# A new order at the seam between a scan loop and an attention stage

### What does this kernel compute?

```python
def ssm(x):                                   # _L0_attn_ref
    gate, xBC, dt = split(x @ in_proj_w.T)
    x, B, C = split(silu(causal_conv4(xBC) + conv_b))
    y = ssd_scan(x, B, C, D, dt) * silu(gate)
    y = y.reshape(..., 8, 1024)
    y = y * rsqrt(mean(y * y, -1) + 1e-5)     # one root per token and group
    return (y.reshape(..., 8192) * norm_w) @ out_proj_w.T
def xattn(x, ctx):                            # _L0_xattn_ref
    f = rmsnorm(ctx, fn_w)
    q, k = rmsnorm(x @ Wq.T + bq, qn_w), rmsnorm(f @ Wk.T + bk, kn_w)
    return softmax(q @ k.T / sqrt(512)) @ f
def ffn(x):                                   # _L0_ffn_ref, W = sc[g_idx] * (w4 - (z4[g_idx] + 1))
    g, u = split(x @ W_gu)
    return (silu(g) * u) @ W_down
x = layernorm(x + ssm(x)); x = layernorm(x + xattn(x, ctx)); x = layernorm(x + ffn(x))
```

### What does the change do?

At the loop's end VectorE gets a written-out order (`finish`), the last scan writes `bank_gate`, ScalarE squares the last tile before it scales it, and GpSimd adds one more tile to the collected squares, so that two products per row tile are left of three. The sums stand before the last quarter of the output product of tile 6. The indices are loaded to tiles of their own in the attention block and the tables made there. Two of four key subtractions go to GpSimd, within the loop's end. In the attention, GpSimd adds the squares of the queries, TensorE sums one product per row tile instead of four, and several instructions of VectorE, ScalarE, GpSimd and TensorE change places.

```diff
 last_squares (PE):
-                pe.wait_ge(S["sq_sum"], 8 * GROUPS - 2)
+                pe.wait_ge(S["sq_sum"], 8 * GROUPS - 1)
-                    for n, part in enumerate((sqa[:], sq[:, 0, :], sq[:, 1, :])):
+                    for n, part in enumerate((sqa[:], sq[:, 1, :])):
 finish (PE):
                     scan(last, 6)
                     transpose_x(last, 7)
-                    out_project(last, 5, (0, 1, 2))
+                    out_project(last, 5, range(TT))
                 if j == 1:
-                    scan(last, 7)
-                    out_project(last, 5, (3,))
-                    out_project(last, 6, range(TT))
+                    pe.wait_ge(S["gate_s"], 8 * GROUPS)
+                    scan(last, 7, bank_gate)
+                    out_project(last, 6, (0, 1, 2))
+                    last_squares()
+                    out_project(last, 6, (3,))
                 if j == 2:
-                    out_project(last, 7, (0,)).then_inc(ln_s["acc"], 1)
-                    last_squares()
-                    for tt in range(1, TT):
+                    for tt in range(TT):
                         out_project(last, 7, (tt,)).then_inc(ln_s["acc"], 1)
 DVE:
+            def finish():
+                last, n = GROUPS - 1, 8 * GROUPS
+                take_tokens(n - 2, 6)
+                silu(n - 1, 7)
+                split_y(n - 3, 5)
+                scores(last, 7)
+                take_tokens(n - 1, 7)
+                gate_y(n - 2, 6)
+                split_y(n - 2, 6)
+                gate_y(n - 1, 7, bank_gate)
+                halve(GROUPS, 1)
+                take_sums(last)
+                split_y(n - 1, 7)
...
-            for n in range(3):
-                one_hot(nc, dve, t["hot"], raw, gate_th, "gu", 4, n)
-            take_sums(GROUPS - 1)
-            one_hot(nc, dve, t["hot"], raw, gate_th, "dn", 10, 0)
...
-            one_hot(nc, dve, t["hot"], raw, gate_th, "dn", 10, 1)
             normalize_in(nc, dve, ln_s, out_acc, ln, 0)
-            one_hot(nc, dve, t["hot"], raw, gate_th, "dn", 10, 2)
 POOL:
+                if isinstance(g, int) and p == 8 * GROUPS:
+                    low_key(0)
...
             root(GROUPS - 1)
+            low_key(1)
             root_in(nc, pool, ln_s, ln, t["neg_half"], 0)
 attention, PE:
             def sum_queries(b):
-                pe.wait_ge(S["ssq"], KT * b + KT)
+                pe.wait_ge(S["sq_add"], (KT - 1) * (b + 1))
                 pe.wait_ge(S["q_lo"], KT * b + 1)
                 for t in range(2):
-                    for d in range(KT):
-                        ins = nc.tensor.matmul(bank_sums(b)[:, 2 * t:2 * t + 2], sq[:, d, t * P:t * P + P], ones2[:],
-                                               start=(d == 0), stop=(d == KT - 1))
+                    ins = nc.tensor.matmul(bank_sums(b)[:, 2 * t:2 * t + 2], sq[:, 0, t * P:t * P + P], ones2[:],
+                                           start=True, stop=True)
...
-            sum_queries(0)
             score(0)
+            sum_queries(0)
             score(1)
...
             attend(0)
+            pe.wait_ge(S["q_lo"], 2 * KT)
+            pe.wait_ge(hot["gu"][2], 3)
+            gather_part(0)
+            attend(1)
             sum_queries(1)
-            attend(1)
-            pe.wait_ge(S["q_lo"], 2 * KT)
-            gather_part(0)
+            gather_part(1)
             score(2)
             transpose_y(0)
-            gather_part(1)
             score(3)
 attention, DVE:
             normalize_sum(1)
             add_group_of(nc, S, x, banks, rstd, x, 2)
+            normalize_in(nc, dve, S, x, ln, 1)
             low_x(0)
-            normalize_in(nc, dve, S, x, ln, 1)
...
+            for n in range(3):
+                one_hot(nc, dve, hot, idx["gu"], at_idx["gu"], "gu", 4, n)
             mean(0)
...
             maximum(1)
+            for n in range(3):
+                one_hot(nc, dve, hot, idx["dn"], at_idx["dn"], "dn", 10, n)
             for d in range(KT - 1):
                 low_query(1, d)
 attention, POOL:
+            def add_queries(b):
+                for d in range(1, KT):
+                    pool.wait_ge(S["ssq"], KT * b + d + 1)
+                    reach(pool, S["sq_add"], (KT - 1) * b + d - 1)
+                    nc.gpsimd.tensor_tensor(sq[:, 0, :], sq[:, 0, :], sq[:, d, :], ALU.add).then_inc(S["sq_add"], 1)
...
-            split_low(0, 1, 2, 3)
+            add_queries(0)
             query_root(0)
-            split_low(4, 5, 6, 7)
-            query_root(1)
+            split_low(0, 1, 2, 3, 4, 5, 6, 7)
+            add_queries(1)
             split_low(8, 9)
             row_root(0)
+            query_root(1)
             row_root(1)
             split_low(10, 11)
```

More of the change, by code:

```diff
@@ L679, in main_loop @@
     rstd, ln, ln_s = t["rstd"], t["ln"], t["ln_s"]
-    names = ("k_hi ld_idx rows mask gate_th gate_s x_th x_silu tr x_tok ex sc y_mm y_a y_g y_hi y_lo "
+    names = ("k_hi rows mask gate_th gate_s x_th x_silu tr x_tok ex sc y_mm y_a y_g y_hi y_lo "
              "y_sq sq_sum o_hi o_lo o_mm ss_mm ms rstd acc_out").split()
@@ L740, in _ @@
             load_w(GROUPS, 1)
-            for m in ("gu", "dn"):
-                sp.dma_start(t["hot"][m][1][:], dram[f"group_{m}"]).then_inc(S["ld_idx"], 16)
             for j in range(3):
                 load_o(*lag(GROUPS, j, 3))
[L745 to L749, removed]
         @block.tensor
@@ L758, in project, with scan @@
                 return ins
-            def scan(g, j):
+            def scan(g, j, bank=bank_y):
                 n = 8 * g + j
@@ L771, in scan @@
                             ins = nc.tensor.matmul(
-                                bank_y[64 * h:64 * h + 64, b * SEQ + s * P:(b + 1) * SEQ],
+                                bank[64 * h:64 * h + 64, b * SEQ + s * P:(b + 1) * SEQ],
                                 x_tok[:, j % 2, 2 * b + s, 64 * h:64 * h + 64],
@@ L804, in last_squares @@
             def last_squares():
[L806 removed]
+                pe.wait_ge(S["sq_sum"], 8 * GROUPS - 1)
                 pe.wait_ge(S["y_sq"], 8 * GROUPS)
[L808 removed]
+                pe.wait_ge(S["y_g"], 8 * GROUPS - 1)
                 for tt in range(TT):
                     ts = slice(tt * P, tt * P + P)
[L811 removed]
+                    for n, part in enumerate((sqa[:], sq[:, 1, :])):
                         ins = nc.tensor.matmul(bank_y[:, 2 * tt:2 * tt + 2], part[:, ts], t["ones2"][:], start=(n == 0),
[L813 removed]
+                                               stop=(n == 1))
                 ins.then_inc(S["ss_mm"], 1)
@@ L892, in tanh_x, with scale_y, square_y @@
                 nc.scalar.activation(bank_x[:], v[:, j % 2, :], ACT.Tanh).then_inc(S["x_th"], 1)
+            def scale_y(m, oj):
+                reach(act, S["y_g"], m + 1)
+                reach(act, S["o_mm"], m - 1)
+                nc.scalar.activation(y_hi[:, oj % 2, :], yg[:, oj % 2, :], ACT.Copy,
+                                     scale=norm_w[:, bass.ds(m, 1)]).then_inc(S["y_hi"], 1)
+            def square_y(m, oj):
+                reach(act, S["y_g"], m + 1)
+                reach(act, S["sq_sum"], m if oj == 2 else m - 1)
+                nc.scalar.activation(sq[:, oj % 2, :], yg[:, oj % 2, :], ACT.Square).then_inc(S["y_sq"], 1)
             def step(g, j, A, T, U, O):
@@ L899, in step @@
                     m = 8 * og + oj
[L900 to L906, removed]
+                    if isinstance(g, int) and m == 8 * GROUPS - 1:
+                        square_y(m, oj)
+                        scale_y(m, oj)
+                    else:
+                        scale_y(m, oj)
+                        square_y(m, oj)
                 if U:
@@ L913, in step @@
                     nc.scalar.activation(o_hi[:, uj % 2, :], raw_o[:, uj % 2, :], ACT.Copy).then_inc(S["o_hi"], 1)
+                if isinstance(g, int) and p == 8 * GROUPS:
+                    act.wait_ge(S["x_mm"], 8 * GROUPS)
+                    for kt in range(KT):
+                        nc.scalar.activation(x_hi[:, kt, :], t["k_t"][:, kt, 0:CTX], ACT.Copy).then_inc(S["k_hi"], 1)
                 if ahead:
@@ L937, in _ @@
             steps(act, step)
-            act.wait_ge(S["x_mm"], 8 * GROUPS)
-            for kt in range(KT):
-                nc.scalar.activation(x_hi[:, kt, :], t["k_t"][:, kt, 0:CTX], ACT.Copy).then_inc(S["k_hi"], 1)
         @block.vector
@@ L997, in add_group, with split_y, gate_y @@
                                                    op0=ALU.mult, op1=ALU.add).then_inc(S["acc_out"], 1)
+            def split_y(m, kj):
+                reach(dve, S["y_hi"], m + 1)
+                reach(dve, S["o_mm"], m - 1)
+                nc.vector.scalar_tensor_tensor(out=y_lo[:, kj % 2, :], in0=yg[:, kj % 2, :],
+                                               scalar=norm_w[:, bass.ds(m, 1)],
+                                               in1=y_hi[:, kj % 2, :].bitcast(F32), op0=ALU.mult,
```

(137 more changed lines are left out.)

### What did one profiled run look like?

How to read it: one execution, slowest core, us unless ns; L and a number is a source line. 1 busy time by engine, 2 the same in 40 slices (tenths; PEclk the granted TensorE clock), 3 DMA queues, 4 the chain that set the end, 5 groups by cost and what they waited for, 6 DMA issues and landing times. The chain is left out here.

```text
span 973.4 us, 16941 instructions
## 1 busy us (share of the span) xinstructions
PE 921.8 (95%) x4958; PEld 723.0 (74%) x4958; DVE 820.6 (84%) x1187; ACT 608.6 (63%) x1201; POOL 333.3 (34%) x295
## 2 busy tenths in 40 slices
PE   6899789999999999999999999999999869889996
PEld 5787667777777777777777777777777658667774
DVE  5998678889888888988888898899889875878885
ACT  6766577776776877777677777767767535222222
POOL 1331122432432433333333422422423334434543
PEclk9999989999999999999999999999999979999998
DMA  8631244444444345445345345345445120400001
GB/s 282 237 131 29 87 131 160 164 156 156 144 157 161 135 155 168 129 154 169 129 154 169 129 152 171 129 147 175 131 155 173 54 64 1 117 1 1 1 1 44
DMA packets 99176, 121.80 MB, mean 125 GB/s; under 512 B 8535, under 2 KB 75135, under 8 KB 99005
## 3 DMA queue, kind: packets, MB, share of 16 engines
q1 hardware_dynamic: 99133, 121.27, 38.4%
HBM read 119.81 MB, written 1.44 MB: 125 GB/s over the span
## 5 line engine op out<-in xcount | busy, mean ns | idle before, releaser
L41 PE MATMUL bank<-x_hi,w_hi 128*128 128x512 f32 x580 | 230.5, 397 | 16.0 <-DVE x_lo L445 7.3
L644 DVE SCALAR_TENSOR_TENSOR m_v<-bank,conv_w,m_v 128x510 f32<-128x510 f32 (+2 forms) x240 | 178.9, 746 | 62.0 <-ACT m_v L928 43.2
L41 PE MATMUL bank<-x_lo,w_hi 128*128 128x512 f32 x580 | 228.0, 393 | 0.0
L41 PE MATMUL bank<-x_hi,w_lo 128*128 128x512 f32 x580 | 227.9, 393 | 0.0
L1088 POOL TENSOR_TENSOR m_o_lo<-m_raw_o,m_o_hi 128x512 fp32r<-128x512 f32 x64 | 82.0, 1281 | 415.0 <-DVE m_y_lo L1031 408.3
L41 PEld LDWEIGHTS bank<-x_hi,w_hi 128*128 128x128 f32 x580 | 110.3, 190 | 40.6 <-DVE x_lo L445 7.3
L884 ACT ACTIVATE m_ex<-csb,ncs_tok 128x256 f32<-128x256 f32 x256 | 128.1, 500 | 16.0 <-DVE m_sc L958 15.7
L41 PEld LDWEIGHTS bank<-x_hi,w_lo 128*128 128x128 f32 x580 | 110.2, 190 | 23.5
L41 PEld LDWEIGHTS bank<-x_lo,w_hi 128*128 128x128 f32 x580 | 110.5, 191 | 22.3
L958 DVE TENSOR_TENSOR m_sc<-m_ex,cb 128x1536 f32<-128x1536 f32 x64 | 112.5, 1759 | 4.0 <-ACT m_ex L886 4.0
L41 PE MATMUL bank<-m_o_hi,m_y_hi 128*128 128x512 f32 x256 | 106.2, 415 | 1.6 <-DVE m_y_lo L1031 1.6
(11 more groups left out here) (226 smaller groups left out, 1666.6 us busy)
## 6 DMA issues: line engine op xcount, KB each, us to landing
raw_main<-in_w_main SPq DMA_DIRECT2D x66, 512.0 KB, 5.9
csb<-cs_rows SPq DMA_DIRECT2D x64, 512.0 KB, 3.7
csb<-cs_rows SPq DMA_DIRECT2D x64, 256.0 KB, 5.2
m_raw_o<-in_w_out SPq DMA_DIRECT2D x64, 256.0 KB, 5.9
raw<-in_w_side SPq DMA_DIRECT2D x17, 256.0 KB, 3.7
xt<-in_ctx_t SPq DMA_DIRECT2D x8, 256.0 KB, 4.3
k_t<-in_q_dn SPq DMA_DIRECT2D x8, 256.0 KB
feat<-in_ctx_tok SPq DMA_DIRECT2D x2, 768.0 KB, 8.6
```

Source lines behind the costliest of these rows:

```text
L41: ins = nc.tensor.matmul(out, w, x, start=first and n == 0, stop=last and n == len(pairs) - 1, skip_group_check=extra)
L644: return nc.vector.scalar_tensor_tensor(out=v3[:, :, k:], in0=p3[:, :, 0:SEQ - k], scalar=w, in1=v3[:, :, k:], op0=ALU.mult, op1=ALU.add)
```

### How fast was the old version?

| | before |
|---|---|
| median of 3 runs | 975.59 us (973.49 to 977.58) |
| the profiled execution's own time | 975.14 us |
| its span in the profile | 973.4 us |
| TensorE (PE) busy | 921.8 us, 95% |
| VectorE (DVE) busy | 820.6 us, 84% |
| ScalarE (ACT) busy | 608.6 us, 63% |
| GpSimd (POOL) busy | 333.3 us, 34% |

### What happened to the run time?

| | before | after |
|---|---|---|
| median | 975.06 us of 4 runs (973.49 to 977.58) | 969.05 us of 4 runs (967.70 to 969.46) |
| the profiled execution | 975.14 us, span 973.4 us | 969.28 us, span 966.4 us |

What follows compares the result with a forecast made beforehand. TensorE, busy 95% of the span, was taken as the bound, with gains only between the loops. About 6 us at the loop's end plus attention's terms summed to 9 to 10, less one: 967 us, likely 961.5 to 972.

Steps and rivals of the forecast that it cites:

- The loop's end: End of the scan loop: earlier mean, tables out of the chain, two key subtractions to GpSimd; together about 6 us.
- about 2 was said: End of the scan loop: the table operations leave the chain from mean to transposes, about 2 us more.
- forecast near 780.3: End of the scan loop: the group mean on TensorE, at 784.7 us before, comes near 780.3, over 4 us earlier.
- in time it has: End of the scan loop: GpSimd takes two key subtractions in time it has; no separate cost was given.
- Attention's start: Start of attention: row tile 1 normalized earlier (0.6 us), smaller query sums (half counted), less clock loss (1 to 2 us).
- The sums: Attention: two sums of query squares shrink from 16 products to 2 each, about 1.5 us each, half of it counted.
- The clock's 1 to 2 us: Projections after the loop's end: with a shorter TensorE gap they lose less to the granted clock (0.80), 1 to 2 us.
- the moved tables cost nothing: Attention, 810 to 820 us: the tables cost VectorE 4.6 us, but it is busy only 4.0 of 10 us there.
- I count on little: Attention behind the moved tables: little gain expected from the reordering there; no size given.
- The rival named: Attention: first product waits for GpSimd's eight splits, 1.3 us apiece; about 980 us; slower by over 0.5%: 0.04.

### Why was the prediction right, and which term failed?

The forecast was 967 us, within 961.5 to 972, with 0.82 for faster by over 0.5%; the kernel went from 975.06 to 969.05 us, a ratio of 0.9938 (0.9913 to 0.9963). The main cause of the gain is the end of the scan loop: with that part alone, the attention in its old order and the tables put where VectorE waited, the kernel took 967.90 us beside 973.89 for the kernel before, a ratio of 0.9937. The new attention orders win and lose about the same. What they lose, they lose because two kinds of VectorE's work run beside GpSimd's splits: the tables, and the four word extractions (shift and mask of the packed weights, 128 x 128 each). A split is a subtraction by which GpSimd makes the low half of a 128 x 512 tile, in about 1.3 us.

- **The loop's end was put at about 6 us.** From the transposes of the last scan tile to those of the normalized rows it went from 20.4 to 15.2 us: 5.2. The mean came 3.5 us earlier in this count, and the way from the mean to the transposes shrank by 1.8 us, because the tables left it (about 2 was said). The mean was missed by 1.5 us: forecast near 780.3, it came at 781.8; 0.6 us of that was there at the transposes of the last scan tile already. Ahead of it, TensorE waited 0.67 us for VectorE's low half of tile 6's outputs, which took 1.40 us, where the same operation took 0.99 before and 0.74 on the tile ahead. It ran beside the first of the two key subtractions that GpSimd was given "in time it has": GpSimd had the time, but the row beside it grew. How much each part of the new loop's end is worth (its own bank, the squares first, the smaller sums, the tables gone) no run separates.
- **Attention's start was put at 2 to 4 us** for the earlier normalization, the smaller sums and the clock. From the transposes to the first scores it went from 15.0 to 12.3 us: 2.7. With the old attention behind the new loop's end it was 14.4, so some 2.1 of the 2.7 came with the new orders. The sums were put at 2 products each after the change; the profile counts 16 before and 4 after, and the second sum went from 1.84 to 0.50 us, 1.3 instead of 1.5. The granted clock from 775 to 800 us rose from 0.80 to 0.93, where TensorE now idled 5.2 of 25 us instead of 7.8. The clock's 1 to 2 us are borne out by the run with the old attention: TensorE did the same work from the transposes to the first attention product in 27.1 us instead of 29.3.
- **The step that failed: that the moved tables cost nothing since VectorE was busy 4.0 of 10 us there.** TensorE's gap before the first attention product went from 0.4 to 5.1 us. The four word extractions took 4.91 us instead of 0.87, and the three table operations for the down projection 5.2 instead of 3.06. Both stood beside the splits that the change had put, eight in a row, behind the first root of the queries. With only the four extractions moved to a place where GpSimd was idle, they took 0.86 us, the gap fell to 1.97 us and the kernel to 964.73 us, at 0.9906 of the kernel before. With only GpSimd's first four splits moved away instead, the extractions took 0.87 us at their old place and the kernel 965.19 us. Idle time of VectorE was counted as free. But the extractions had been measured where GpSimd was idle for the moment, and its work of 5.1 us from 810 to 820 became 9.0. For the tables the stretching is seen in their rows alone; no run took the collision from them and left them in their place.
- **Why the gap cost more than its 5.1 us.** After it, the products of the first attention product followed one another at 0.43 us instead of 0.23: the granted clock, 1.00 up to the gap, was 0.50 from 816 to 822 us. From the first to the second attention product it was 5.3 us. With the extractions moved early and the down tables late, which closed the gap to 0.4 us, it was 3.3: about 2 us at the lower of the clock's two levels (1.2 instead of 2.4 GHz).
- **What was not counted, and gave time back: the later orders.** From the third scores to the third attention product it went from 11.5 to 8.0 us, and with the old attention behind the new loop's end it is 11.5 again. Some of these 3.5 us is work that now stands ahead of the third scores (TensorE's second gather for the weights' expansion), so the safer count is from the first attention product to the third: 19.3 us before, 19.4 with the old attention, 16.9 with the new, or 2.5 us, although the 2 us lost to the clock fall into it. Which of the new places of expansion, maxima and exponentials gives it was not tested. "I count on little" was too low by about that much. It offsets most of the failed step by luck, so the total came out near; the total alone would have hidden both.
- **The rival named was GpSimd's queue,** with attention waiting for the splits themselves, for about 980 us. GpSimd was the right engine, but not by its queue: TensorE waited for VectorE's low half of the exponentials, and VectorE for GpSimd.

The Trainium skill states the mechanism, in "SBUF — State Buffer", section "Who interferes with whom": VectorE and GpSimd share one pair of ports to SBUF, the on-chip memory; a VectorE instruction with two SBUF inputs contends with a GpSimd instruction that reads SBUF, and so does a one-input one in a two-port mode, which `tensor_scalar` can enter. There, whoever issues first has the pair for the whole instruction, and the other "fully blocks". This case's traces agree: one extraction took 0.28 us alone and a median of 1.34 us in the row below, about the length of one split (5.09 us for four, 1.27 each), while the row maximum, which reads TensorE's accumulator banks (PSUM) and not SBUF, took 0.68 us beside a split and 0.68 to 0.69 without. The view is that of one line in the changed kernel, from 804 to 809.2 us; it gives the minimum, median and maximum in ns.

```profile
L1714 DVE TENSOR_SCALAR a_nib<-a_q_gu,a_shift_gu x4: 1122/1343/1345, 804.2 to 807.7; 128x128 uint32<-128x128 uint32 x4
```

What stays open: how much would be won with the tables, too, clear of GpSimd in the new order. Moving them behind the exponentials (967.36 us) only had them collide with the next GpSimd work, and TensorE wait 3.0 us for the weights' expansion; a better place was not tried. The new attention behind the old loop's end was not run either. And 2.0 to 2.9 us of the changed kernel's time lie outside the span, where the kernel before and the run with the old attention have 1.7 to 1.8; no row shows what that is.

### What carries over to other kernels?

Before moving a VectorE operation between SBUF tiles into idle time, look at GpSimd's row in the same stretch as it will be after the change, and price the operation as if it took turns with what runs there: here four extractions of 0.87 us together became 4.91. Such a collision is in no view of waits; it shows as the same instruction with two durations, and the trace of the kernel before already had that pair (0.68 and 1.39 us for a key subtraction of one line). When a change has many parts, follow one common event through both traces step by step: here the gain rose to 8.0 us at the first scores, fell to 3.0 at the third and rose to 7.6 by the end, and the sum looked like a modest gain of the intended kind.

### What did the runs show that was not expected?

Small operations lost most here. Four extractions of 0.28 us each ran in turn with four splits, in over five times their time together (4.91 against 0.87 us), while the subtraction of 128 x 512 beside the splits took twice its time (1.39 against 0.68 us). GpSimd lost too: its second four splits took 7.30 us beside the tables and 5.07 with the tables moved away. The place of four short VectorE instructions was worth about 3 us of a 969 us kernel.
